# One exponential over both PSUM banks of a unit, with one wait and one release, in a graph attention and graph convolution kernel

**Profiler page.** The page is one execution under the profiler, slowest core; times in us unless marked ns, Lnnn a source line. Parts: engine busy times, 40 slices in busy tenths (PEclk is TensorE's granted clock), DMA queues, the critical chain, the costliest instruction groups (busy, mean ns, idle before and its releaser), DMA issues.

```text
span 6752.6 us, 98908 instructions
## 1 busy us (share of the span) xinstructions
PE 6394.9 (95%) x35760; PEld 2496.7 (37%) x35760; DVE 5963.8 (88%) x10517; ACT 2767.9 (41%) x5206; POOL 1963.2 (29%) x1879
## 2 busy tenths in 40 slices
PE   5899999999999999999999999999999999999999
PEld 1233343333433334333343334433344333433334
DVE  5999889998899978999889997899978999789981
ACT  0066601665026650366404663056620566116660
POOL 1233312333123321333213332133411334123320
PEclk9999999999999999999999999999999999999999
DMA  4333433334233342333423334243332444334310
GB/s 107 106 107 108 106 88 100 106 105 113 79 102 109 102 107 81 106 109 100 107 82 107 109 107 97 84 112 107 110 90 84 112 110 112 84 91 112 103 54 6
DMA packets 278021, 661.87 MB, mean 98 GB/s; under 512 B 90331, under 2 KB 129947, under 8 KB 277019
## 3 DMA queue, kind: packets, MB, share of 16 engines
q1 hardware_dynamic: 277530, 655.55, 36.3%
HBM read 630.81 MB, written 24.58 MB: 97 GB/s over the span
## 4 chain that ended last, share of the span: by engine, by line
DVE 49%; PE 45%; issue 4%; ACT 2%; DMA 1%; SPq 0%; DVEq 0%; POOL 0%; ACTq 0%; POOLq 0%
DVE pB L730 15%; PE pB L635 13%; DVE misc L690 10%; DVE pA L730 8%; PE pO L530 6%; PE pA L462 5%; DVE pA L680 4%; PE pB L462 4%; PE pB L506 3%; PE pB L518 3%; DVE pB L680 3%; PE misc L472 2%; DVE cm L690 2%; PE pA L518 2%; PE pA L506 2%
## 5 line engine op out<-in xcount | busy, mean ns | idle before, releaser
L970 ACT ACTIVATE E<-pB 125x500 f32<-125x500 f32 x3072 | 1632.4, 586 | 915.6 <-PE pB L518 889.8
L730 DVE SCALAR_TENSOR_TENSOR pB<-pB,MT 125x1000 f32<-125x1000 f32 x1536 | 1885.8, 1230 | 77.7 <-PE pB L506 76.3
L635 PE MATMUL pB<-AT,M3S 125*64 125x500 fp8e4 x10368 | 1251.6, 380 | 37.7 <-DVE M3S L883 37.6
L1110 POOL TENSOR_SCALAR MT<-AT 125x1000 bf16<-125x1000 f32 x576 | 593.3, 1030 | 2285.3 <-issue 2106.7
L690 DVE CUSTOM_DVE_ANT_0 misc<-misc,M 125x500 f32<-125x500 f32 x1728 | 1171.4, 678 | 65.5 <-PE misc L472 65.2
L530 PE MATMUL pO<-E,VA 125*17 125x500 f32 x9216 | 1195.2, 591 | 4.1 <-ACT E L970 4.0
L1100 POOL TENSOR_SCALAR M<-A 125x1000 bf16<-125x1000 f32 x576 | 603.1, 1047 | 2037.6 <-DVE cm L680 1425.9
L680 DVE CUSTOM_DVE_ANT_0 pA<-pA,M 125x1000 f32<-125x1000 f32 x720 | 869.2, 1207 | 312.9 <-PE pA L462 299.1
L970 ACT ACTIVATE E<-pA 125x500 f32<-125x500 f32 x1536 | 819.1, 586 | 534.5 <-PE pA L518 527.3
L518 PE MATMUL pB<-FQ,FO 98*125 98x500 bf16 x3072 | 971.9, 398 | 27.0 <-DVE pB L730 26.7
L730 DVE SCALAR_TENSOR_TENSOR pA<-pA,MT 125x1000 f32<-125x1000 f32 x768 | 946.0, 1232 | 44.8 <-PE pA L506 42.8
(11 more groups left out here) (88 smaller groups left out, 3749.6 us busy)
## 6 DMA issues: line engine op xcount, KB each, us to landing
A<-in_adj SPq DMA_DIRECT2D x576, 437.5 KB
AT<-in_adj_turned SPq DMA_DIRECT2D x576, 437.5 KB
A<-in_adj SPq DMA_DIRECT2D x576, 50.8 KB
AT<-in_adj_turned SPq DMA_DIRECT2D x576, 50.8 KB
scratch<-M3S SPq DMA_DIRECT2D x48, 375.0 KB, 4.1
FS<-scratch SPq DMA_DIRECT2D x288, 62.5 KB, 3.0
FO<-scratch SPq DMA_DIRECT2D x48, 375.0 KB, 12.6
E<-in_x_turned SPq DMA_DIRECT2D x8, 750.0 KB, 23.0
```

The source lines that it names most:

```text
L635: last = mm(bank[F * h:F * h + F, 0:C], M3[:, l % 2, t, a, :], AT[:, tile, N // 2 * h + C * j:N // 2 * h + C * j + C].bitcast(FP8), start= ...
L730: v.scalar_tensor_tensor(out=pu, in0=pu, scalar=0.0, op0=ALU.max, in1=MT[:, e % RING, s // PAIRS % 2, :].unsqueeze(1).broadcast_to([P, 2, C]),
L970: nc.scalar.activation(E[0:P, s % 4, C * a:C * a + C], bank_b(s)[0:P, a, 0:C], ACT.Exp, scale=0.2).then_inc(exp_done, 1)
L1110: g.tensor_scalar(MT[:, e % RING, :, :], AT32[:, e % 2, :, :], -1.0, BIG, ALU.add, ALU.mult).then_inc(mt_ready, 1)
```

**Timings so far.**

- median of 3 runs: 6755.26 us (6752.68 to 6756.08)
- profiled execution, its own time: 6754.39 us
- its span: 6752.6 us
- PE busy: 6394.9 us (95%)
- DVE busy: 5963.8 us (88%)
- ACT busy: 2767.9 us (41%)
- POOL busy: 1963.2 us (29%)
- mean granted clock: 0.987

**Computes.**

```python
scores = jnp.einsum('hbnd,hbdm->hbnm', f_self, f_other)
masked = a_h * scores
masked = jnp.where(masked >= 0, masked, 0.2 * masked)
masked = masked / jnp.sqrt(jnp.float32(ATT))
masked = masked + jnp.where(a_h == 0, -1e9, 0.0)
attn = jax.nn.softmax(masked, axis=-1)
attn = attn * jnp.where(a_h == 0, 0.0, 1.0)
node_features = jax.nn.relu(jnp.einsum('bhnm,bhmo->bhno', attn, feats) + bias)
x = _layernorm(x + node_features)
...
# layer 1: three graph convolutions A @ (H Wm^T) + H Ws^T + b, relu between, then x = layernorm(x + H)
```

**Patch.** The two matmuls of L518 release ScalarE once, after the second, where each did so before. ScalarE waits once and runs one exponential over both banks, 125 x 1000 elements, where it ran two of 125 x 500; it increments exp_done once. The L506 matmuls of a unit wait once, ahead of the first, for the whole exponential of unit s-3, where each of the two waited for its own half. The counts that other engines wait for are rewritten to match.

```diff
@@ sync: load_others
-                    sp.wait_ge(sx_full, b * ALL * 2)
+                    sp.wait_ge(sx_full, b * ALL)
@@ tensor: scores_b
+                if s >= 3:
+                    pe.wait_ge(exp_done, b * ALL + s - 2)
                 for a in range(2):
                     h = 2 * pair + a
-                    if s >= 3:
-                        pe.wait_ge(exp_done, b * ALL * 2 + 2 * (s - 3) + 1 + a)
                     last = mm(bank_b(s)[0:P, a, 0:C], FO[0:KS, h, P * (i % T):P * (i % T) + P],
@@ tensor: exponent_b
-                    mm(bank_b(s)[0:P, a, 0:C], FO[0:KX, h, P * (i % T):P * (i % T) + P], FQ[:, k % 2, h, :],
-                       start=False, stop=True, skip_group_check=True).then_inc(sx_full, 1)
+                    last = mm(bank_b(s)[0:P, a, 0:C], FO[0:KX, h, P * (i % T):P * (i % T) + P], FQ[:, k % 2, h, :],
+                              start=False, stop=True, skip_group_check=True)
+                last.then_inc(sx_full, 1)
@@ tensor: values_b
-                pe.wait_ge(exp_done, b * ALL * 2 + 4 * i + 4)
+                pe.wait_ge(exp_done, b * ALL + 2 * i + 2)
@@ scalar: exp_b
-                for a in range(2):
-                    act.wait_ge(sx_full, b * ALL * 2 + 2 * s + a + 1)
-                    nc.scalar.activation(E[0:P, s % 4, C * a:C * a + C], bank_b(s)[0:P, a, 0:C], ACT.Exp, scale=0.2
-                                         ).then_inc(exp_done, 1)
+                act.wait_ge(sx_full, b * ALL + s + 1)
+                nc.scalar.activation(banks(E[0:P, s % 4, :]), bank_b(s)[0:P, :, 0:C], ACT.Exp, scale=0.2
+                                     ).then_inc(exp_done, 1)
@@ gpsimd: quarter
-                    pool.wait_ge(sx_full, (b * NC + k - 1) * 2 * UNITS)
+                    pool.wait_ge(sx_full, (b * NC + k - 1) * UNITS)
```

**Estimate beforehand.** In-order TensorE was taken to set the pace in pass B; 288 pairs losing 0.3 us gave 86 us at most, taken as 65 us, plus 0 to 10 us beside pass A. Forecast 6822 us, range 6775 to 6865 us.

**Outcome.** Run time went up by 0.86%.

The changed kernel takes 6813.38 us (median of 4 runs, 6812.02 to 6816.4), against 6755.67 us before (4 runs): 57.7 us more, a ratio of 1.0086 with a 95% interval of 1.007 to 1.0102. The granted clock is 0.988, as before (0.987).

The account below looks back on a forecast made before the run.

Parts of the forecast that it names:

- The bound: Pass B without pass A: in-order, nearly always busy TensorE sets the pace, about 3.0 us for a pair of steps.
- Two lengthenings: Pass B without pass A: exponential starts at about 1565.0, not 1564.79; both L506 matmuls wait for all, ending 1566.65, not 1566.33.
- The wide operation: ScalarE's single exponential on 1000 elements: 1.00 to 1.07 us, a little under the 1.06 us of the two.
- The sum: Pairs without pass A lose 0.25 to 0.35 us each; 288 x 0.3 = 86 us at most, 65 us taken.
- 86 us at most: Upper limit of the loss without pass A: 36 pairs in each of 8 graphs, 288 x 0.3 us.
- What hides: Some pairs without pass A are already held up by VectorE and hide a part; 65 us taken of 86 us.
- With pass A beside it: Pass B steps with pass A: the half score stands between, so little is lost, 0 to 10 us.
- The other side: Shorter single operation and fewer waits on TensorE and ScalarE shorten the handover: about 6735 us; faster by over 0.2%: 0.07.

**Why the prediction was right.**

The main cause, shown: in the last 72 units of pass B of each graph, where no pass A stands beside it, TensorE now stands still for the exponential. That stretch grew from 944.1 to 1001.2 us over the eight graphs, 57.1 us, and the kernel lost 57.7 us. A pair below is two steps of TensorE's program, with the work on two units; a free pair is one at the 19 of 36 places in such a stretch where nothing else lengthens it before the change.

- **The bound.** The prediction said that TensorE's in-order program sets the pace, at 3.0 us a pair in that stretch, and that its second score matmul already touched the end of the exponential. For the stretch it was so: 2.96 us, with nothing but TensorE in the chain that ended last. Afterwards that chain held 1.01 us of ScalarE in each free pair. For the rest of pass B it was not: there the chain, read near 1485 and 1492 us, holds VectorE alone, and its relu and half maximum make the 3.48 us of the commonest pair.
- **Two lengthenings.** It said that the exponential would start later, as it has to wait for both matmuls, and that both following score matmuls would wait for all of it. Each was tried alone on the kernel before. With the late start alone the kernel took 6786.7 us, with the joint wait alone 6786.7 us, against 6756.1 us: about 30.6 us each. A free pair grew by 0.21 us in each.
- **The wide operation.** It put it at 1.00 to 1.07 us; it takes 1.00 us, against 1.06 us for two. With two halves put back under the changed waits the kernel took 6822.0 us, and a free pair 3.38 in place of 3.32 us. So fusing the operation helped by 0.06 us a pair, and its waits took 0.42 us. The Trainium skill, page "Perfetto Trace Analysis", section "Optimizing Scalar/DVE Operations", says that an operation of ScalarE has a fixed cost of about 51 ns on PSUM beside that of its elements, and that grouping can improve throughput if the engine is saturated. The trace comes near the size (0.06 us saved); ScalarE was busy 41% of the span, so there was no throughput to gain. The same section of the Trainium skill says that where the engine isn't saturated but causes bubbles on others, breaking up instructions may let work be done sooner: that is the kernel before.
- **That length is the cause.** The waits cost through the time that they put on the way to the end of the exponential, and no cost of their own was seen. With the changed waits kept and the exponential of those units cut to half its elements (0.59 us), a free pair took 2.90 us and the kernel 6748.1 us, against 6757.3 us before on that chip. The page "ScalarE: Activation LUTs" of the Trainium skill, section "What ACT_TABLE_LOAD costs", gives 0.833 ns an element; the traces agree: 1003 - 587 = 416 ns for 500 elements is 0.832 ns.
- **The term mis-sized.** The sum took 0.3 us a pair, from a range of 0.25 to 0.35 us; a free pair lost 0.36 us. It reckoned 0.58 us for the two score matmuls after the wait, and they took 0.64 us. So "86 us at most" was a limit drawn too low (288 x 0.36 = 104 us). What hides was mis-sized the other way: it was taken as about a quarter (65 of 86 us), and was nearly half (57 of 104 us). The two misses cancel, and that the predicted 6822 us stood only 9 us above the measured 6813.4 us is in part luck.
- **What hides.** The free places lost 52.2 us and the 17 others 5.6 us, measured from pair to pair. Six of the others hold a projection matmul of 1.1 us in seven of the graphs; such a pair takes 3.98 us in both kernels. In several more, as the prediction said, VectorE was late already: pairs of 3.39 us before, held by the relu, take 3.32 us now. Over the whole execution TensorE waited 57.6 us for the exponential that it did not wait for before, and its waits for the relu fell from 43.4 to 23.9 us.
- **With pass A beside it.** The prediction gave 0 to 10 us, since a half score matmul stands between the two steps; it was nothing (3171.8 and 3171.5 us). The half score does stand there, but it starts so late because it waits 0.45 us for VectorE. As VectorE sets the pace there, the later end of the exponential (1492.76 us) still comes before TensorE could go on (1493.03 us).
- **The other side.** Fewer waits and a shorter operation were to bring the time down to 6735 us. The shorter operation gave back 8.6 us (6822.0 to 6813.4), and no run showed a gain from fewer waits.

A reordering that was to hide the exponential behind the value matmuls made the kernel slower still, 6846.9 us: the exponential left the chain, but VectorE's relu of 1.22 us came into it, and a free pair took 3.47 us. So two loops pass through TensorE's program, one over ScalarE and one over VectorE, and moving matmuls to shorten the one lengthened the other.

**What to carry to other kernels.**

Two half operations with a wait and a release each are a pipeline between the engines; fusing them saves one fixed cost and gives up the overlap at both ends, and here the ends were worth seven times the fixed cost (0.42 against 0.06 us). Before fusing, look in the stage with the least other work for the wait that the fused operation would lengthen, compare the way through it with what the waiting engine has to do meanwhile, and count the places where nothing else hides it. In the stages where another engine set the pace, here VectorE, the same longer way cost nothing. An engine at 41% busy can be on the critical path by its latency, and its busy time may fall by 142 us while the kernel gets slower.

**What the runs showed of the hardware.**

- Two exponentials of 125 x 500 in a row span 1.06 us, not 2 x 0.587 = 1.17 us: their records overlap by about 0.1 us, and so one wide operation saves only 0.06 us.
- One operation of ScalarE that reads across two PSUM banks with a gap between them takes 1.003 us for 1000 elements, with the same median out of both PSUM tiles that it reads (pA and pB); that is 0.416 us more than for 500 elements in one bank. No run reads 1000 elements without the gap, so what the gap costs is not shown apart.
- From the end of an exponential to the weight load of the matmul that waits for it, about 0.04 us pass; from there the two L506 matmuls take 0.64 us, against 0.58 us where their weights were loaded beside earlier matmuls.
